# Four graph layers on one core: edge networks moved beside the first scatter, wide records, sums by feature

## The chip, the core and the metric

One core of a Trainium2 chip. It has five engines with instruction queues of their own: TensorE (PE, matrix products; its weight loads are listed as PEld), VectorE (DVE), ScalarE (ACT), GpSimd (POOL) and SyncE (SP, which only issues transfers). They meet at semaphores: an instruction can wait until a counter has reached a value, and all that stands behind it in the same queue waits too. Sixteen DMA engines move data; a transfer is issued from the queue of one engine. The metric is the device time of one execution in microseconds, the median of several.

## What is computed

Four layers of message passing on a graph with 3125 nodes and 50000 edges. A node has 160 features: 64 scalars `s` and 32 vectors of three components `v`. In each layer an edge reads the row of its source node, makes a message, the messages are summed by target node, and a map of the sums is added to the node's row, which is then normalised. Layers 0 and 3 sum over `src` and read rows of `dst`; layers 1 and 2 (the filter layers) sum over `dst` and read rows of `src`. The core of layer 1:

```python
hid = jax.nn.silu(edge_scalars @ fc_w1 * _inv(R))     # edge network, 64 -> 64
w = hid @ fc_w2 * _inv(FC_HID)                        # 64 -> 224: a filter for each edge
w1, w2, w3, w4, w5 = jnp.split(w, [64, 128, 160, 192], axis=-1)
es = h_s[edge_src];  ev = h_v[edge_src]               # gathered rows (after a linear map)
m_s1 = w1 * es * e0
m_s2 = w4 * jnp.einsum('eci,ei->ec', ev, e1) * _inv(3)
m_v1 = (w2 * es)[:, :, None] * e1[:, None, :]
m_v2 = w3[:, :, None] * ev * e0[:, :, None]
m_v3 = w5[:, :, None] * jnp.cross(ev, e1[:, None, :]) * _inv(2)
agg_s = jax.ops.segment_sum(mid_s, edge_dst, num_segments=n) * inv_nn
agg_v = jax.ops.segment_sum(mid_v, edge_dst, num_segments=n) * inv_nn
o_s = agg_s @ lin2_ws * a * _inv(S_MID)               # map of the sums
```

Layer 2 is of the same kind with 16 edge inputs, filters of 192 numbers, no cross product, and a mean instead of a sum (so it needs the count of edges of each node).

## The kernel before

Nodes stand in 25 tiles of 128 (`NT`). Edges are sorted by the tile of their target and padded so that each tile has whole groups of 256 (`GROUP`, two columns of 128, `TPG` = 2); there are 220 groups (`NG`). The stages follow each other with a barrier of all engines between them.

**First stage** (L340 to L450). SP loads the keys, DVE computes for every edge its place in the order by `src` (`order_parts`, L135): for each of 25 tiles (buckets) a mask over 391 columns (L202), a running count (the scan of L206), a product (L214) and a sum into `q` (L218). POOL fills blocks of empty records, and SP writes them to DRAM as the initial contents of `rec_s` (6 words a record) and `rec_d` (86 words).

**Second stage** (L453 to L502). POOL sends the small records to their places in `rec_s`: 391 indirect transfers, one for each column of 128 edges (`small_scatter`, L262). Beside it DVE sorts by `dst` in the same way, and SP, ACT and DVE put the wide records into `rec_lin` in the order of the edges (`rows_in_order`, L270): 64 + 16 edge inputs, 4 edge attributes, index and place.

**Layer 0** (`product_layer`, L564). Its gather loop runs over the 220 groups: POOL gathers two columns of rows (L660), DVE makes the one-hot matrix of places and two products (L739 to L745), ACT copies and scales by the distance (L700 to L705), PE sums with the message as weights and the one-hot matrix as moving operand, 5 blocks of 128 features x 2 columns (L794), and DVE adds the result to `acc` (L769). It stands there by feature: [128 features, 5, node]. The contraction after it runs on PE and DVE, and beside it POOL scatters the wide records from `rec_lin` to `rec_d` (`wide_scatter`, L316): parts of 12 columns in two buffers, loaded by SP, each reloaded when its scatters have landed.

**Layers 1 and 2** (`filter_layer`, L1054) have three stages. In the pre-map the nodes' rows are turned, mapped and stored to DRAM; ACT issues the weight loads (L1094), SP the row stores (L1163). In the filter loop over 220 groups SP loads the group's records (L1194) and POOL gathers rows (L1204). PE turns the edge inputs (L1323), ACT copies them out (L1215), PE makes the first layer (L1330), ACT the silu (L1221), PE the filters (L1335), all of it `LEAD` = 4 groups ahead. DVE makes the one-hot matrix (L1264) and the products of rows and filters, the filters read from PSUM (L1274 to L1290), two groups ahead; ACT scales by the edge attributes (L1228 to L1233); PE sums with the one-hot matrix as weights (L1339, L1341), so that the sums stand by node; DVE adds them to `acc` (L1302, L1304). In the post-map the sums are staged, turned on PE, copied out and mapped (L1450 to L1462), a tile at a time.

The order of ACT and PE in a filter loop is written out by hand. ACT's body for group g (L1237): scale the first column of g+1, copy out the inputs of g+4, scale the second column of g+1, silu of g+4. PE's body (L1344): turn the inputs of g+4, filters of g+3, then (once ACT has scaled g) the sums of g, with the first layer of g+4 between its two columns. In every loop DVE's body for g builds g+2 and then evicts g.

Of the kernel before, what the change touches and what calls it, by code (L numbers as in the profile page):

```python
# [34 lines left out]
WS, WD = 6, 86  # L35
D_E64, D_E16, D_E4, D_IDX, D_LOC = 0, 64, 80, 84, 85
# [7 lines left out]
RSLOTS = 8  # L44
DEEP = 16
# [7 lines left out]
def build(nc, t, out):  # L53
# [39 lines left out]
    with top:  # L93
# [36 lines left out]
        bval = sb(early, "bval", [P, NT + 1])  # L130
        tri = sb(early, "tri", [P, P])
        ones_sq = sb(early, "ones_sq", [P, P])


        def order_parts(k, sc):  # L135
# [5 lines left out]
            masks = [sb(sc, f"mask{i}{n}", [P, EJ]) for i in range(2)]  # L141
            cums = [sb(sc, f"cum{i}{n}", [P, EJ]) for i in range(2)]
            mask, cum = masks[0], cums[0]
            prod = sb(sc, "prod" + n, [P, EJ])
# [7 lines left out]
            before = ps(sc, "before" + n, [P, NT])  # L152
            total = ps(sc, "total" + n, [P, NT])
# [4 lines left out]
            b_mask, b_cum, b_prod, b_q = (sem(f"{a}{n}") for a in ("b_mask", "b_cum", "b_prod", "b_q"))  # L158
# [3 lines left out]
            def on_tensor(pe):  # L162
                pe.wait_ge(counted, NT)
                nc.tensor.matmul(before[:], tri[:], counts[:], start=True, stop=True).then_inc(summed, 1)
                nc.tensor.matmul(total[:], ones_sq[:], counts[:], start=True, stop=True).then_inc(summed, 1)

            def on_vector(dve):
# [14 lines left out]
                for b in range(NT):  # L182
                    wait(dve, counted, b - 1)
                    nc.vector.tensor_scalar(masks[b % 2][:], kt[:], float(b), None, ALU.is_equal, ALU.add,
                                            accum_out=counts[:, b:b + 1]).then_inc(counted, 1)
# [3 lines left out]
                link(nc.vector.tensor_scalar(tot, total[:], float(GROUP - 1), None, ALU.add))  # L189
# [6 lines left out]
                link(nc.vector.tensor_tensor(off, before[:], base, ALU.add))  # L196


                def mark(b, slot):
                    wait(dve, b_cum, b - 1)  # L200
                    wait(dve, b_prod, b - 1)
                    nc.vector.tensor_scalar(masks[slot][:], kt[:], bval[:, ds(b, 1)], None, ALU.is_equal).then_inc(b_mask, 1)  # L202

                def count(b, slot):
                    dve.wait_ge(b_mask, b + 1)
                    nc.vector.tensor_tensor_scan(cums[slot][:], ones[:], masks[slot][:], small[:, 4, ds(b, 1)], ALU.mult, ALU.add).then_inc(b_cum, 1)  # L206

                def body(b, slot, turn):
                    more = not (isinstance(b, int) and b == NT - 1)
                    if more:  # L210
                        mark(b + 1, (slot + 1) % 2)
                    dve.wait_ge(b_cum, b + 1)
                    wait(dve, b_q, b)
                    nc.vector.tensor_tensor(prod[:], masks[slot % 2][:], cums[slot % 2][:], ALU.mult).then_inc(b_prod, 1)  # L214
                    if more:
                        count(b + 1, (slot + 1) % 2)
                    dve.wait_ge(b_prod, b + 1)
                    nc.vector.tensor_tensor(q[:], q[:], prod[:], ALU.add).then_inc(b_q, 1)  # L218
                mark(0, 0)
                count(0, 0)  # L220
                steps(dve, NT, 6, body, tail=1)
                dve.wait_ge(b_q, NT)

                dve.wait_ge(ramp_ready, 1)
                link(nc.vector.tensor_copy(pos[k][:], q[:]))
                link(nc.vector.tensor_scalar(part_i[:], pos[k][:], P - 1, None, ALU.bitwise_and))
                link(nc.vector.tensor_copy(mask[:], part_i[:]))
                link(nc.vector.tensor_scalar(part_i[:], pos[k][:], 7, None, ALU.arith_shift_right))
                link(nc.vector.tensor_copy(cum[:], part_i[:]))
                link(nc.vector.scalar_tensor_tensor(q[:], mask[:], float(T), cum[:], ALU.mult, ALU.add))  # L230
                link(nc.vector.tensor_copy(ramp_f[:], ramp_g[:]))
                link(nc.vector.tensor_copy(pos[k][:], q[:]))
# [15 lines left out]
            return on_gpsimd, on_tensor, on_vector, groups_on_vector  # L248


        def small_scatter():

            sent = [sem(f"scattered_s{h}") for h in range(2)]
            BATCH = 16

            def on_gpsimd(pool):
                count = [0, 0]
                for c in range(EJ):
                    rows, h = P if c < JF else ELAST, c // BATCH % 2
                    if c % BATCH == 0:  # L260
                        wait(pool, sent[h], 16 * count[h])
                    pool.indirect_dma_start(rec_s, bass.IndirectOffsetOnAxis(pos["s"][0:rows, c:c + 1].bitcast(U32), 0),  # L262
                                            small_rec["s"][0:rows, c, :], None).then_inc(sent[h], 16)
                    count[h] += 1
                for h in range(2):
                    pool.wait_ge(sent[h], 16 * count[h])
            return on_gpsimd


        def rows_in_order(sc):  # L270

            W = 26
            firsts = list(range(0, JF, W))
            e64b = [sb(sc, f"e64b{h}", [P, W, 64]) for h in range(2)]
            e16b = [sb(sc, f"e16b{h}", [P, W, 16]) for h in range(2)]
            rowsb = [sb(sc, f"rowsb{h}", [P, W, WD]) for h in range(2)]
            attr_in = [sem(f"attr_in{h}") for h in range(2)]
            stored = [sem(f"rows_stored{h}") for h in range(2)]
            attr_placed, small_placed, last_col = sem("attr_placed"), sem("small_placed"), sem("last_column")

            def on_sync(sp):
                def load(i):
                    wait(sp, attr_placed, i - 1)
                    for name, b in (("edge_attr_64", e64b), ("edge_attr_16", e16b)):
                        body = t[name][0:P * JF, :].rearrange("(p j) w -> p j w", j=JF)
                        sp.dma_start(b[i % 2][:], body[:, firsts[i]:firsts[i] + W, :]).then_inc(attr_in[i % 2], 16)
                for i in range(2):
                    load(i)
                for name, col, w in (("edge_attr_64", D_E64, 64), ("edge_attr_16", D_E16, 16)):
                    sp.dma_start(rec_lin[0:ELAST, JF, col:col + w], t[name][P * JF:E, :]).then_inc(last_col, 16)  # L290
                for i in range(len(firsts)):
                    sp.wait_ge(attr_placed, i + 1)
                    sp.wait_ge(small_placed, i + 1)
                    sp.dma_start(rec_lin[:, firsts[i]:firsts[i] + W, :], rowsb[i % 2][:]).then_inc(stored[i % 2], 16)
                    if i + 2 < len(firsts):
                        load(i + 2)
                sp.dma_start(rec_lin[0:ELAST, JF, D_E4:WD], small_rec["d"][0:ELAST, JF, :]).then_inc(last_col, 16)
                for h in range(2):
                    sp.wait_ge(stored[h], 16 * len(firsts[h::2]))
                sp.wait_ge(last_col, 48)  # L300

            def on_scalar(act):
                for i in range(len(firsts)):
                    act.wait_ge(attr_in[i % 2], 32 * (i // 2 + 1))
                    wait(act, stored[i % 2], 16 * (i // 2))
                    nc.scalar.copy(rowsb[i % 2][:, :, D_E64:D_E64 + 64], e64b[i % 2][:])
                    nc.scalar.copy(rowsb[i % 2][:, :, D_E16:D_E16 + 16], e16b[i % 2][:]).then_inc(attr_placed, 1)
# [1260 lines left out]
```

## Time and profile before

| | us |
|---|---|
| median of three runs | 4566.4 (4556.2 to 4567.9) |
| profiled execution | 4580.8 |
| its span, first to last instruction | 4579.1 |

| engine | busy us | share |
|---|---|---|
| PE | 3605.1 | 79% |
| DVE | 3230.3 | 71% |
| POOL | 2569.6 | 56% |
| PEld | 2312.5 | 51% |
| ACT | 2182.3 | 48% |

The shares are means over stages that differ. Busy time of an engine counts only where what ends a stage hangs on it, so the stages have to be read one by one. Matmuls overlap in the array and their ends are modelled: the duration of one is longer than what it adds to a stream. A float32 matmul stands in the trace as two records, a transpose as one. The granted clock is 1.00 at 2.4 GHz and 0.50 at 1.2 GHz.

### The profile page before, as it was taken

What the parts mean: (1) busy time and instruction counts of PE and PEld (TensorE: products, weight loads), DVE (VectorE), ACT (ScalarE), POOL (GpSimd) and SP (SyncE); (2) the same over time, 40 slices, a digit from 0 to 9 for tenths busy, and PEclk for the clock granted to TensorE, in tenths of its full rate; (3) what the DMA queues carried; (4) which work ended last, traced back from release to release, by engine and by line L of the source; (5) the groups of instructions that cost most, each with busy time, mean ns of one, the idle gap of its engine ahead of it and who ended that gap; (6) DMA issues with size and microseconds to landing.
All of it is one profiled execution on the core that took longest, in us unless ns stands there. A gap on an engine that the chain in (4) does not pass through costs nothing. (4 is left out here: it accounts for less than half of the span.)

```text
span 4579.1 us, 79001 instructions
## 1 busy us (share of the span) xinstructions
PE 3605.1 (79%) x19423; PEld 2312.5 (51%) x19423; DVE 3230.3 (71%) x7033; ACT 2182.3 (48%) x8080; POOL 2569.6 (56%) x2565
## 2 busy tenths in 40 slices
PE   0000049999899996999999959999995999978887
PEld 0000049999522223666666834444455999952223
DVE  9510047777577774899999748888876777758887
ACT  0110026666400002988888529999972666640000
POOL 2777767777577772666666116666633777730000
PEclk9999999999999996999999759999986999999998
DMA  6430022222422221333333112233333222269996
GB/s 229 152 124 3 2 65 65 64 65 65 58 71 70 72 60 35 75 74 75 76 75 74 22 29 63 62 63 61 63 38 75 70 69 69 69 96 218 218 224 140
DMA packets 317899, 377.52 MB, mean 82 GB/s; under 512 B 137560, under 2 KB 271986, under 8 KB 315474
## 3 DMA queue, kind: packets, MB, share of 16 engines
q1 hardware_dynamic: 206242, 212.85, 18.6%
q0 software_dynamic: 109504, 162.74, 16.4%
q8 instruction: 56, 0.92, 0.1%
q10 hardware_dynamic: 2032, 0.47, 0.0%
q14 instruction: 65, 0.53, 0.0%
HBM read 309.34 MB, written 66.52 MB: 82 GB/s over the span
## 5 line engine op out<-in xcount | busy, mean ns | idle before, releaser
L794 PE MATMUL psa<-oh,msg 128*128 128x128 f32 x8800 | 1047.9, 278 | 647.0 <-ACT msg L705 598.9
L794 PEld LDWEIGHTS psa<-oh,msg 128*128 128x128 f32 x8800 | 1010.2, 193 | 680.0 <-issue 623.4
L1204 POOL DMA_INDIRECT rowb<-h_rows,recb x880 | 899.0, 1022 | 608.8 <-DVE prod L1274 278.1
L1339 PE MATMUL psa<-msg,oh 128*128 128x320 f32 (+1 forms) x1760 | 736.2, 500 | 0.7 <-DVE acc L1302 0.5
L660 POOL DMA_INDIRECT rowb<-in_x,recs x440 | 436.0, 991 | 147.1 <-issue 130.5
L660 POOL DMA_INDIRECT rowb<-h_rows,recs x440 | 422.1, 959 | 155.4 <-issue 132.9
L262 POOL DMA_INDIRECT rec_s<-small_rec_s,pos_s x391 | 388.8, 994 | 127.4 <-issue 127.4
L335 POOL DMA_INDIRECT rec_d<-stage,pos_d x391 | 375.5, 960 | 146.8 <-issue 118.8
L700 ACT COPY msg<-rowb 128x128 f32<-128x128 f32 x440 | 129.5, 294 | 666.0 <-DMA rowb<-in_x,recs 430.8
L743 DVE TENSOR_TENSOR msg<-rowb,recs 128x384 f32<-128x384 f32 x440 | 245.7, 558 | 264.4 <-DMA rowb<-h_rows,recs 146.8
L1228 ACT ACTIVATE msg<-prod,recb 128x160 f32<-128x160 f32 x880 | 376.3, 428 | 112.8 <-DVE prod L1274 79.3
L1335 PE MATMUL psw<-fc,hid 128*128 128x448 f32 (+1 forms) x880 | 389.9, 525 | 2.9 <-ACT hid L1221 2.9
L1230 ACT ACTIVATE msg<-prod,recb 128x96 f32<-128x96 f32 x1320 | 391.6, 359 | 0.0
L1339 PEld LDWEIGHTS psa<-msg,oh 128*128 128x128 f32 x1760 | 300.4, 190 | 170.7 <-issue 83.2
L769 DVE TENSOR_TENSOR acc<-psa,acc 128x640 f32 x440 | 360.2, 819 | 23.1 <-PE psa L794 22.2
L1274 DVE TENSOR_TENSOR prod<-psw,rowb 128x192 f32<-128x192 f32 (+1 forms) x1320 | 356.2, 325 | 0.0
L1233 ACT ACTIVATE msg<-prod,recb 128x32 f32<-128x32 f32 x1320 | 321.5, 307 | 0.0
L705 ACT ACTIVATE msg<-rowb,recs 128x96 f32<-128x96 f32 x880 | 316.3, 359 | 0.0
L1341 PE MATMUL psb<-msg,oh 128*128 128x320 f32 x880 | 309.2, 433 | 0.0
L704 ACT ACTIVATE msg<-rowb,recs 128x64 f32<-128x64 f32 x880 | 297.9, 338 | 0.0
L953 DVE TENSOR_TENSOR zb<-bc,a1r 128x1344 f32<-128x1344 f32 x168 | 254.9, 1552 | 57.6 <-PE bc L977 34.0
L1302 DVE TENSOR_TENSOR acc<-psa,acc 128x320 f32 (+1 forms) x440 | 245.5, 558 | 52.3 <-PE psa L1339 32.2
(275 smaller groups left out, 5566.4 us busy)
## 6 DMA issues: line engine op xcount, KB each, us to landing
xsb<-x_turned SPq DMA_DIRECT2D x140, 336.0 KB, 11.7
xsb<-x_turned SPq DMA_DIRECT2D x224, 168.0 KB, 11.4
rec_d<-empty_d SPq DMA_DIRECT2D x20, 946.0 KB
recb<-rec_d SPq DMA_DIRECT2D x220, 86.0 KB
rec_lin<-rowsb SPq DMA_DIRECT2D x15, 1118.0 KB, 7.1
stage<-rec_lin SPq DMA_DIRECT2D x32, 516.0 KB
rowb<-h_rows,recb POOLq DMA_INDIRECT x880, 2.7
e64b<-in_edge_attr SPq DMA_DIRECT2D x15, 832.0 KB
```

Of the source, the lines that this page charges most:

```text
L262: pool.indirect_dma_start(rec_s, bass.IndirectOffsetOnAxis(pos["s"][0:rows, c:c + 1].bitcast(U32), 0), small_rec["s"][0:rows, c, :], None) ...
L335: pool.indirect_dma_start(rec_d, bass.IndirectOffsetOnAxis(pos["d"][0:rows, c:c + 1].bitcast(U32), 0), stage[h][0:rows, k, :], None).then_ ...
L660: pool.indirect_dma_start(rowb[g % DEEP][:, k, :], None, rows, bass.IndirectOffsetOnAxis(recs[:, TPG * g + k, S_IDX:S_IDX + 1].bitcast(U32 ...
L769: nc.vector.tensor_tensor(a, psa[slot % 2][:, 0:A_W].rearrange("p (b q) -> p b q", b=5), a, ALU.add).then_inc(evac_done, 1)
L794: last = nc.tensor.matmul(b[:, q * P:(q + 1) * P], m[:, k, q * P:(q + 1) * P], o[:, k, :], start=(k == 0), stop=(k == TPG - 1), skip_group ...
L1204: pool.indirect_dma_start(rowb[slot][:, k, :], None, h_dram, bass.IndirectOffsetOnAxis(recb[slot][:, k, D_IDX:D_IDX + 1].bitcast(U32), 0)) ...
L1228: last = nc.scalar.activation(m[:, k, 0:C], pr[:, k, 0:C], ACT.Copy, scale=rb[:, k, D_E4:D_E4 + 1])
L1230: last = nc.scalar.activation(m[:, k, 352 + 96 * i:448 + 96 * i], pr[:, k, 224 + 2 * NV * i:320 + 2 * NV * i], ACT.Copy, scale=rb[:, k, D_ ...
L1233: last = nc.scalar.activation(m[:, k, 352 + NV * i:384 + NV * i], pr[:, k, 224 + NV * i:256 + NV * i], ACT.Copy, scale=rb[:, k, D_E4 + 1 + ...
L1274: return nc.vector.tensor_tensor(dst, w[:, :, wcol:wcol + NV].unsqueeze(2).broadcast_to([P, TPG, m, NV]), x_, ALU.mult)
L1335: nc.tensor.matmul(psw[slot % 2][:, 0:TPG * NW], hid[slot % 2][:], fc2[:], start=True, stop=True).then_inc(fc2_done, 1)
L1339: last = nc.tensor.matmul(psa[b][:, 0:WA], oh[slot % SLOTS][:, k, :], msg[slot % SLOTS][:, k, 0:WA], start=st, stop=en)
```

## The change

Five things are changed together.

1. **Edge networks.** Both layers of layer 1's network and the first layer of layer 2's are evaluated in the second stage, in `rows_in_order`, for 196 pairs of columns, in the order of the edges, on PE, ACT and DVE. The results go into the records: 224 filters of layer 1 (two of their parts already times `e0`), 4 attributes, index, place and the 64 hidden numbers of layer 2. A record grows from 86 to 294 words. The empty records are written to `rec_d` in layer 0's gather loop and no longer in the first stage; `wide_scatter` moves parts of 7 columns.
2. **Filter loops.** Layer 1's has no edge network left. Layer 2's turns the 64 hidden numbers of both columns (`turn_hid`), ACT copies them out (`turn_out`), PE makes the filters. The filters of layer 1 are read from the record in SBUF.
3. **Sums by feature.** The messages are the weights and the one-hot matrix moves, as in layer 0: 5 (layer 1) or 4 (layer 2) blocks of 128 features; the accumulator stands by feature.
4. **Maps.** The post-map uses the accumulator's blocks as weights, five or four matmuls a tile, with the weights of the map laid out in `wp`; nothing is turned or staged. Differences of the cross product and sums of the dot product go into the signs and repeats of those weights, which SP loads in the pre-map (20 and 19 transfers) and ACT scales.
5. **Sort.** Masks of all buckets are kept. The order is made for the first 96 columns (`EDGE`), with a scan and a predicated copy for each bucket; the small scatter starts, and DVE does the other 295 columns beside it (`rest_on_vector`); POOL waits for them at column 96.

The core of the diff:

```diff
-WS, WD = 6, 86
+WS, WD = 6, 294
+EDGE = 96
...  order_parts: one bucket
+                def number(b):
+                    wait(dve, merged, b - 2)
+                    to = firsts[:, b, :] if h == 0 else cums[b % 3][:, a:z]
+                    start = small[:, 4, b:b + 1] if h == 0 else firsts[:, b, EDGE - 1:EDGE]
+                    nc.vector.tensor_tensor_scan(to, ones[:, a:z], masks[:, b, a:z], start, ALU.mult, ALU.add).then_inc(counted_on, 1)
+                def merge(b):
+                    dve.wait_ge(counted_on, b + 1)
+                    wait(dve, merged, b)
+                    nc.vector.copy_predicated(q[:, a:z], masks[:, b, a:z].bitcast(U32), ...).then_inc(merged, 1)
...  rows_in_order: PE and ACT, pair j
+                for j in range(NP):
+                    if j + 2 < NP:
+                        turn(j + 2)          # two transposes
+                    if j + 1 < NP:
+                        layer1(j + 1)        # two matmuls, 128 columns
+                    layer2(j)                # one matmul, 448 columns
...
+                for j in range(NP):
+                    if j + 2 < NP:
+                        copy_turned(j + 2)
+                    if j + 1 < NP:
+                        silu(j + 1)
+                    place(j)
...  wide_scatter
-            COLS = 12
+            COLS = 7
...  layer 0, SP in the gather loop
+                                sp.wait_ge(empty_ready, 1)
+                                for i in range(T // EMPTY):
+                                    sp.wait_ge(agg_done, 2 * i + 1)
+                                    sp.dma_start(rec_d[...][:, i * EMPTY:(i + 1) * EMPTY, :], empty_d[:]).then_inc(cleared_d, 16)
...  filter loop, ACT (one_l is layer 1)
+                            def turn_out(g, slot):
+                                act.wait_ge(turned, g + 1)
+                                wait(act, filtered, g - 1)
+                                nc.scalar.copy(hidT[slot % 2][:], psT[slot % 2][:, 0:P]).then_inc(turned_out, 1)
+
+                            def body(g, slot, turn):
+                                if not one_l and (not isinstance(g, int) or g + LEAD < NG):
+                                    turn_out(g + LEAD, slot + LEAD)
                                 act.wait_ge(prod_ready, g + 1)
                                 wait(act, agg_done, g - (SLOTS - 1))
...                              six activations, the last one:
                                 last.then_inc(scaled, 1)
...  filter loop, PE
+                            def turn_hid(g, slot, turn):
                                 pe.wait_ge(rec_in[slot], (turn + 1) * 16)
+                                wait(pe, turned_out, g - 1)
...                              for both columns: matmul of the hidden numbers with ident
+                                last.then_inc(turned, 1)
...
                             def body(g, slot, turn):
+                                if not one_l:
+                                    if not isinstance(g, int) or g + LEAD < NG:
+                                        turn_hid(g + LEAD, (slot + LEAD) % RSLOTS, turn + (slot + LEAD) // RSLOTS)
+                                    if not isinstance(g, int) or g + LEAD - 1 < NG:
+                                        filters(g + LEAD - 1, slot + LEAD - 1)
+                                    pe.wait_ge(pads_ready, g + 1)
+                                pe.wait_ge(prod_ready, g + 1)
+                                pe.wait_ge(scaled, g + 1)
                                 wait(pe, evac_done, g - 1)
+                                for q in range(NQ):
+                                    for k in range(TPG):
+                                        last = nc.tensor.matmul(b[:, q * P:(q + 1) * P], m[:, k, MB + q * P:MB + (q + 1) * P], o[:, k, :],
+                                                                start=(k == 0), stop=(k == TPG - 1), skip_group_check=True)
+                                last.then_inc(agg_done, 1)
...  post-map, PE
+                            for t_ in range(NT):
+                                wait(pe, taken, t_ - 3)
+                                for q in range(NQ):
+                                    last = nc.tensor.matmul(pO[t_ % 4][:, 0:NO], acc[:, q, t_ * P:(t_ + 1) * P], wp[:, q, :], start=(q == 0), stop=(q == NQ - 1))
                                 last.then_inc(mapped, 1)
```

## Rows read from the trace of the kernel before

**Rows 1.** Stages: length; PE, PEld, DVE, ACT, POOL busy (count); clock, DMA share, GB/s.
```profile
0.00:91.00 91.00, 1.05 (x4) 0.92 (x4) 84.78 (x182) 4.26 (x3) 11.82 (x20) 1.00 0.69 263
91.00:612.00 521.00, 1.05 (x4) 0.93 (x4) 107.22 (x251) 30.33 (x30) 388.84 (x391) 1.00 0.19 66
612.00:1200.00 588.00, 522.14 (x4486) 508.03 (x4487) 444.27 (x933) 366.86 (x1414) 435.98 (x440) 0.99 0.32 68
1200.00:1722.00 522.00, 505.71 (x2294) 151.92 (x2293) 369.90 (x251) 43.16 (x67) 375.55 (x391) 0.99 0.23 67
...
1813.00:2570.00 757.00, 749.52 (x3080) 499.78 (x3080) 684.53 (x1981) 663.45 (x2421) 459.44 (x440) 0.99 0.32 73
2570.00:2635.00 65.00, 61.04 (x300) 60.63 (x300) 38.36 (x225) 17.67 (x52) 0.00 (x0) 0.52 0.00 0
2729.00:3403.00 674.00, 665.03 (x2200) 321.93 (x2200) 544.41 (x1326) 609.35 (x2421) 439.56 (x440) 0.98 0.33 61
3403.00:3466.00 63.00, 60.83 (x300) 59.67 (x300) 35.81 (x178) 15.98 (x50) 0.00 (x0) 0.52 0.00 0
```

**Rows 2.** Timeline, first gather loop: start, length, engine, line, instruction, [idle before it, releaser].
```profile
1196.27 0.36 ACT L705 ACTIVATE msg<-rowb,recs 128x96 f32<-128x96 f32 x1
1196.77 2.47 PE L794 MATMUL psa<-oh,msg 128*128 128x128 f32 x20 [0.83 <-ACT msg L705]
```

**Rows 3.** Timeline of the second filter loop, PE and the ACT instruction after it.
```profile
3002.05 0.38 PE L1323 MATMUL psT<-ident,recb 128*16 128x128 f32 x2
3003.77 0.48 PE L1330 MATMUL psH<-eT,fc 64*128 64x128 f32 x2
3004.29 0.28 ACT L1221 ACTIVATE hid<-psH 128x128 f32<-128x128 f32 x1
3005.26 0.81 PE L1335 MATMUL psw<-fc,hid 128*128 128x384 f32 x2
```

**Rows 4.** Timeline of the first filter loop, ACT.
```profile
2199.89 0.51 ACT L1215 COPY eT<-psT 64x128 f32<-64x128 f32 x2
2200.43 0.43 ACT L1228 ACTIVATE msg<-prod,recb 128x160 f32<-128x160 f32 x1
2200.76 0.89 ACT L1230 ACTIVATE msg<-prod,recb 128x96 f32<-128x96 f32 x3
```

**Rows 5.** PE alone in short stretches: length, busy (records), granted clock, DMA, GB/s.
```profile
852.10:855.50 3.40, 1.65 (x14) 0.97 0.26 72
855.50:858.90 3.40, 3.40 (x18) 0.53 0.23 59
858.90:862.40 3.50, 3.50 (x35) 1.00 0.23 60
1176.40:1200.20 23.80, 17.65 (x143) 1.00 0.89 50
```

**Rows 6.** Small scatter (L262) in stretches: length, POOL busy (transfers), clock, DMA, GB/s.
```profile
120.00:180.00 60.00, 47.95 (x40) 1.00 0.02 2
180.00:262.00 82.00, 58.17 (x61) 1.00 0.98 366
...
280.00:606.00 326.00, 245.58 (x256) 1.00 0.03 3
```

**Rows 7.** Gathers, same columns: L660 in layer 0's loop, L1204 in layer 1's.
```profile
700.00:800.00 100.00, 76.19 (x79) 1.00 0.26 65
...
2200.00:2300.00 100.00, 63.28 (x60) 1.00 0.32 75
```

**Rows 8.** Timeline of the first stage, DVE: the scans.
```profile
29.94 0.21 DVE L193 TENSOR_TENSOR_SCAN small_s<-ones_s,small_s 128x25 f32<-128x25 f32 x1
...
33.04 1.02 DVE L206 TENSOR_TENSOR_SCAN cum_s<-ones_s,small_s,mask_s 128x391 f32<-128x391 f32 x1
...
35.24 1.02 DVE L206 TENSOR_TENSOR_SCAN cum_s<-ones_s,small_s,mask_s 128x391 f32<-128x391 f32 x1
```

**Rows 9.** Timelines of POOL and SP at the wide scatter's last reload.
```profile
1702.87 0.96 POOL L335 DMA_INDIRECT rec_d<-stage,pos_d  x1 [0.30 <-issue]
...
1705.12 0.33 SPq L331 DMA_DIRECT2D stage<-rec_lin  x1
```

## What I predict, and how it is worked out

> **What bounds the kernel now.** I read the busy times by stage first [rows 1], then the order in time of the engines inside the two filter loops [rows 2 to 4], then the granted clock [rows 5], and last the rate of POOL's transfers [rows 6, 7]. What to see in [rows 1]: no engine bounds the whole span, each stage has its own limit. Sorting (0 to 91 us) is DVE, 84.8 of 91 us. From 91 to 612 POOL issues 391 small scatters and all else lies in their shade. The first gather loop (612 to 1200) is POOL again, with PE close behind. From 1200 to 1722 PE is busy 506 of 522 us while POOL scatters the wide records. The two filter loops (757 and 674 us) are PE: 750 and 665 us busy. So a filter loop gets faster by what leaves PE, as long as the engines still run beside each other; work put into the shade of POOL before 612 is free while it stays shorter than POOL.
>
> **The change, part by part.** I sum against the profiled execution, 4580.8 us with a span of 4579.1; it is 14.4 us above the median of the runs (4566.4), so I put the sum on the median.
>
> *Sort in two parts.* One bucket costs 2.20 us now, from scan to scan, 1.02 of it the scan of 391 columns; a scan of 25 costs 0.21 [rows 8]. By the line through these two, 96 columns cost 0.37. The predicated copy that replaces three operations is in no row: its bounds are 0 and the 1.18 us that those three take (2.20 - 1.02); I take 0.2, near the smallest DVE row. A bucket of the first part then costs some 0.5 us (overlap included), 25 of them 13 instead of 55 us, and the closing operations, a quarter as wide, some 2 us less: the first scatter starts near 47 us instead of 91.
>
> What takes over is POOL. A small scatter costs 1.50 us while DVE sorts (40 in 60 us), 1.34 while the DMA engines are 98% busy (61 in 82) and 1.27 alone (256 in 326) [rows 6]. DVE has 107 us of work in this stage now [rows 1]; the rest of the first order adds 31 (25 buckets of 295 columns at 1.1, and the closing), the second order saves 11, and 20 (group table, constants) come after the rows: DVE sorts beside POOL for 107 us, until 154. In 107 us POOL issues 71; the other 320 at 1.34 end at 47 + 107 + 429 = 583, against 607 now. **Term: -24 us** (-44 if all go at 1.27; the other end is the third rival).
>
> *Edge networks in that shade.* In a stream a PE record of 128 columns costs 0.12 us (20 take 2.47 [rows 2]). For each of 196 column pairs PE makes two transposes (one record each), two matmuls of 128 columns (two records each) and one of 448 (0.87, from 0.81 for 384 [rows 3]): 0.24 + 0.48 + 0.87, some 1.65 us with the gaps; one by one, with their ends, they would take 0.38 + 0.96 + 0.87 = 2.2. ACT has six copies of about 0.21 to 0.26 [rows 4], DVE one. So 196 x 1.65 = 323 us, and 404 if each part of five pairs waits 2 us for its load behind a 1.5 MB store (at 2.2 a pair 431). That starts at 154 and ends, with the 20 us that DVE has left, between 497 and 578 (605): hidden under POOL's 583 but for the worst case, +22. The traffic, 75 MB, fits: the DMA engines moved 366 GB/s there [rows 6]. If the cover is gone, every us of rows counts.
>
> *Clearing of the wide records*, 66 MB, moves from the first stage into the first gather loop. At 366 GB/s it is 181 us of the engines, 0.31 of the 588 us, where they are 0.32 busy now [rows 1]. Sixteen row buffers stand between the gathers and their use. **0** (to +15).
>
> *Wide scatter.* SP reloads a buffer when its last scatter has landed: 1.3 us after POOL has issued it (1703.8 to 1705.1 [rows 9]); issue (0.33) and a load of 1 MB, 3 us at 366 GB/s and as an estimate 2.5 to land, make it 7.1, against the 8.8 us, 7 x (0.96 + 0.30), that POOL needs for the other buffer. Hidden, narrowly. **+3** for the longer first load; +60 if each of 56 parts waited 1 us.
>
> *First filter loop.* PE loses the transposes, both layers and keeps ten 128-column sums, the very set of 20 records that the first gather loop runs: 2.47 us [rows 2]. DVE: one-hot, seven products and an eviction of 640 columns, some 2.45; ACT six activations, 2.1. POOL: two gathers, 1.25 each where DVE is light, as in the first gather loop (79 in 100 us), 1.67 in a filter loop, there mostly held back by DVE [rows 7]. Nothing waits in a ring: DVE is two groups ahead, ACT works on a group as soon as its products stand. With four engines between 2.1 and 2.5 I take 2.7 a group (2.5 to 3.05): 220 x 2.7 + 12 for filling = 606 against 757. **-151** (-195 to -75).
>
> *Second filter loop.* Here the change adds a wait that forms a ring. ACT's body for group g now begins with the copy of the turned hidden rows of g+4, and only then scales group g. That copy waits for PE's turn of g+4, which stands in PE's body g, behind the sums of g-1; these wait for ACT's scaling of g-1. Queued behind ACT's wait is the scaling of g itself, for which PE's sums of g wait. So ACT scales while PE has only the small filter matmul to do, and PE sums while ACT stands. Before, ACT scaled group g+1 in body g, one group ahead, and nothing closed. One turn of the ring: ACT's end to PE's start 0.14 (1196.63 to 1196.77); 16 records of sums and 4 of the turn, which is the same stream of 20 at 128 columns, 2.47 [rows 2]; PE's end to ACT's start 0.04 (3004.25 to 3004.29 [rows 3]); the copy 0.25 (half of 0.51); six activations of 96 columns, three of which take 0.89, so 0.27 apart and 0.36 for the last: 1.69 [rows 4]. Sum 4.6 us; the filter matmul (0.81 [rows 3]) fits beside ACT. 216 x 4.6 + 4 x 2.5 + 14 for filling = 1018 against 674. **+344** (4.3 to 5.0 a group: +279 to +430).
>
> *Maps without turning.* A tile needs ten fp32 records of 192 columns, half of 384, so 10 x 0.2 = 2.0 us or less, in place of 2.5 (63 us for 25 tiles); in the second, eight of 161 and one count: 42 us instead of 63. **-34** for both [rows 1]; +30 if both stay at the lower clock, at which they run now (0.52).
>
> *The pre-maps* issue 20 and 19 weight loads on SP, 0.33 us each or more [rows 9], ahead of the row stores; ACT issues six and one fewer. **0** (-3 to +6).
>
> Sum: -24 + 0 + 3 - 151 + 344 - 34 = **+138 us**, so 4566 + 138 = 4704.
>
> The granted clock is the one thing the ring could change. At the end of the first gather loop PE worked 17.65 of 23.8 us, in bursts of 2.47 us like the ring's, and kept the full 2.4 GHz; at 855 us, after 1.65 us of work in 3.4, it was granted 1.2 GHz for a while [rows 5]. The ring's idle stretch, partly filled by the filter matmul, looks more like the former, so I take the full clock.
>
> **The rivals.** (1) *The ring doesn't bind*, and the result is faster. This decides if PE's sums of g-1 don't hold back the turn of g+4, or ACT's part is far shorter than the activations in [rows 4]. Then the second loop goes by PE alone: 2.47 + 0.7 = 3.1 a group, 220 x 3.1 + 14 = 696, +22 instead of +344: 4382 us. Against it: both engines work in order, and the waits can be read off the code.
>
> (2) *The ring at half clock.* PE's part doubles, 4.94: 7.06 us a turn, 216 x 7.06 + 34 = 1559, +541 on the forecast: 5245. For it: the slices at 855 us, 18 records in 3.4 us instead of 35 [rows 5]. The Trainium skill, "TensorE: Matmul & The Clock Gate" (A second HAM failure mode: psum-queue depth-cycling), says that frequent small idle times between groups of matmuls make the clock swing between its two levels; by that rule this rival would hold in part. The trace disagrees where it shows such bursts: granted clock 1.00 from 1176 to 1200 us.
>
> (3) *The edge networks show.* They run where PE had been idle; if PE stays at 1.2 GHz, a pair costs 3.3 us, 196 pairs 647, and 154 + 647 + 20 = 821 replaces 583: +238, 4942 us. Against it: the filter loops, with the same mix of transposes and matmuls and PE as their limit, run at 0.98 and 0.99 [rows 1].
>
> (4) *The port.* The products of the first filter loop read their filters from SBUF instead of PSUM. A scatter cost 1.50 us beside the busiest DVE [rows 6]; at that price two gathers make 3.0 a group, 220 x 0.3 = +66: 4770 us. The Trainium skill, "SBUF — State Buffer" (Who interferes with whom), states that DVE operations with two inputs in SBUF contend with GpSimd for one pair of ports; the first gather loop, whose products are of that kind, shows nothing of it [rows 7].
>
> **How the numbers follow.** Forecast 0.69, rival 1 0.08, rival 2 0.06, rival 3 0.07, rival 4 0.10. The time is the forecast's, 4704. The forecast's own range is 4600 (ring 4.3, first loop 2.5, all hidden) to 4850 (ring 5.0, loop 2.8, wide scatter late); to leave out no more than 2 in 10 it is widened to rival 3: 4600 to 4950. A difference of 0.3% (14 us) is what a measurement can tell from none. Faster 0.08 (rival 1), within it 0.03 (the ring at 4.0 with the first loop at 2.5), slower 0.89.
>
> **What would show it.** The second filter loop: groups 4.6 us apart, ACT idle until the turn's matmul, PE idle until ACT's last scaling, PE's clock near 1.0. The first filter loop: about 600 us, no engine over 95% busy. First scatter near 47 us, gather loop's start near 590. The prediction is wrong if the second filter loop takes under 800 us or its clock is at 0.5, if DVE's rows end after POOL's scatters, or if POOL waits for stage loads in the wide scatter.

## The result, and the profile after

The changed kernel takes 4966.4 us (median; 4961.3 to 4975.1) against 4562.7 for the kernel before, measured beside it: a ratio of 1.089, 95% interval 1.086 to 1.091. The sign was forecast, the size was not: 4704 was predicted, with a range that ended at 4950. The profiled execution has a span of 4968.6 us, 389.5 more than the one of before.

The first view is the profile by stage: stretch, length, then busy time (count) of PE, PEld, DVE, ACT and POOL, granted clock, DMA share, GB/s. It answers to [rows 1].

```profile
0.00:45.00 45.00, 1.05 (x4) 0.93 (x4) 39.40 (x134) 4.84 (x4) 10.54 (x19) 1.00 0.40 106
45.00:150.00 105.00, 11.99 (x34) 7.53 (x34) 100.83 (x261) 5.98 (x23) 83.36 (x72) 1.00 0.05 10
150.00:559.00 409.00, 407.70 (x969) 233.47 (x970) 47.84 (x150) 155.27 (x726) 305.23 (x320) 1.00 0.36 115
559.00:825.00 266.00, 241.49 (x570) 137.42 (x569) 44.94 (x136) 91.87 (x430) 0.54 (x2) 0.96 0.31 111
825.00:1434.00 609.00, 532.32 (x4537) 514.36 (x4537) 448.99 (x931) 380.92 (x1448) 446.58 (x440) 0.97 0.60 175
1434.00:1936.00 502.00, 495.90 (x2242) 145.24 (x2242) 366.55 (x245) 28.92 (x34) 374.52 (x391) 1.00 0.70 232
...
2041.00:2670.00 629.00, 545.02 (x4400) 519.78 (x4400) 535.10 (x1758) 444.93 (x1320) 472.86 (x440) 0.97 0.57 139
2670.00:2713.00 43.00, 40.86 (x250) 40.60 (x250) 11.24 (x26) 1.65 (x2) 0.00 (x0) 1.00 0.01 1
2803.00:3810.00 1007.00, 717.20 (x4836) 521.25 (x4836) 536.48 (x1540) 409.98 (x1539) 418.43 (x440) 0.99 0.23 51
3811.00:3852.00 41.00, 38.93 (x243) 38.68 (x243) 18.51 (x54) 0.00 (x0) 0.00 (x0) 0.84 0.00 1
```

Two stretches stand out. From 559 to 825 POOL has nothing left to scatter (0.54 us busy), and PE works 241 of 266 us: the edge networks have come out from under POOL. From 2803 to 3810 no engine is busy for more than 717 of 1007 us: the second filter loop is held by waits.

The sum by stretches, each from the first instruction of one stage to the first of the next (the sums of a filter loop: to the start of their last record), in the two profiled executions:

| stretch | before | after | forecast | measured |
|---|---|---|---|---|
| start to first gather of layer 0 | 620.5 | 824.9 | -24 | +204 |
| first gather loop | 597.8 | 609.7 | 0 | +12 |
| wide scatter, norm, pre-map | 597.3 | 606.3 | +3 | +9 |
| first filter loop | 752.3 | 628.8 | -151 | -123 |
| maps and norm up to the second filter loop | 164.5 | 133.0 | part of -34 | -32 |
| second filter loop | 668.9 | 1005.6 | +344 | +337 |
| maps and norm up to the last gather loop | 105.5 | 83.3 | part of -34 | -22 |
| the rest | 1072.3 | 1077.0 | 0 | +5 |

One row is wrong by 228 us, and the whole miss is 252 (390 against 138). The other rows differ by 28 at most.

The wrong row first. The timeline of PE in the edge networks (start, length, engine, line, instruction):

```profile
402.06 0.42 PE L374 MATMUL psT<-ident,e64b 128*128 128x128 f32 x1
402.27 0.42 PE L375 MATMUL psT<-ident,e16b 128*32 128x128 f32 x1
402.48 0.63 PE L380 MATMUL psH<-eT,fc1a 128*128 128x128 f32 x2
403.05 0.79 PE L381 MATMUL psH<-fc1b,eT 32*128 32x128 f32 x2
403.77 1.86 PE L387 MATMUL psw<-fc2a,hid 128*128 128x448 f32 x2
405.42 0.42 PE L374 MATMUL psT<-ident,e64b 128*128 128x128 f32 x1
```

A column pair takes 405.42 - 402.06 = 3.36 us and PE has no gap in it. The prediction had 1.65 to 2.2. That is about twice what was reckoned; the second layer alone shows 1.86 us, not 0.87. The stage table says clock 1.00 for this stretch, but the trace records its first change of the clock only near 800 us, and ahead of the first recorded change the column shows 1.00, here against the records. The records themselves have to be read. The kernel before has the same matmul, 448 columns, in its first filter loop, and there it stands at either level (two lines of its timeline, then two stretches of that loop):

```profile
1817.65 1.86 PE L1335 MATMUL psw<-fc,hid 128*128 128x448 f32 x2 [0.73 <-ACT hid L1221]
...
1906.47 0.92 PE L1335 MATMUL psw<-fc,hid 128*128 128x448 f32 x2
```

```profile
1816.00:1831.50 15.50, 11.75 (x24) 5.58 (x25) 6.48 (x20) 5.47 (x18) 11.84 (x13) 0.50 0.33 81
1900.00:1960.00 60.00, 60.00 (x250) 40.23 (x249) 55.64 (x162) 53.58 (x197) 35.72 (x36) 1.00 0.32 76
```

1.86 us is that matmul at 1.2 GHz (granted 0.50), 0.92 at 2.4 GHz. No record of the second layer in the edge networks is shorter than 0.84 us (two of them make up the 1.86); a later run that raises the clock has them at 0.54. So PE did the edge networks at 1.2 GHz from the first pair to the last.

The second filter loop, one turn of it in the changed kernel:

```profile
2819.44 2.02 PE L1465 MATMUL psa<-oh,cm 128*128 128x128 f32 x16 [1.12 <-DVE cm L1413]
2821.39 0.44 PE L1444 MATMUL psT<-ident,recb 128*64 128x128 f32 x4
2821.76 0.91 PE L1450 MATMUL psw<-fc,hidT 128*128 128x384 f32 x2
2821.88 0.27 ACT L1346 COPY hidT<-psT 128x128 f32<-128x128 f32 x1 [2.58 <-PE psT L1444]
2822.04 1.70 ACT L1368 ACTIVATE cm<-cm,recb 128x96 f32<-128x96 f32 x6
...
2823.99 1.24 PE L1465 MATMUL psa<-oh,cm 128*128 128x128 f32 x9 [1.32 <-ACT cm L1368]
```

This is the ring as forecast. ACT stands 2.58 us until PE has turned the rows of a later group, then copies (0.27) and scales (1.70); PE does the filter matmul meanwhile, stands 1.32 us for the last scaling, and sums. A turn is 2823.99 - 2819.44 = 4.55 us (4.6 predicted). The first line names DVE as what PE waited for: its instruction ended 0.03 us after ACT's last scaling. It belongs to a group two ahead, for which these sums don't wait; the next run shows that it is ACT's order that counts.

### The profile page after: what moved, and what is told of

The parts are those of the page before. It is cut to its first block and busy times, and to the rows that moved or that the text cites. A ratio compares the mean times of both kernels' runs of the same rounds, so it can differ in the third digit from the quotient of the medians.

```text
span 4968.6 us, 85995 instructions
## 1 busy us (share of the span) xinstructions
PE 4068.6 (82%) x24851; PEld 2873.1 (58%) x24851; DVE 3071.7 (62%) x6941; ACT 1962.3 (39%) x7177; POOL 2574.0 (52%) x2563
## 5 line engine op out<-in xcount | busy, mean ns | idle before, releaser
L1465 PE MATMUL psa<-oh,cm 128*128 128x128 f32 x7920 | 992.0, 282 | 379.5 <-DVE cm L1396 204.1
L1465 PEld LDWEIGHTS psa<-oh,cm 128*128 128x128 f32 x7920 | 930.9, 194 | 533.1 <-issue 511.2
L1368 ACT ACTIVATE cm<-cm,recb 128x160 f32<-128x160 f32 (+1 forms) x2640 | 818.8, 390 | 188.3 <-DVE cm L1405 183.4
L779 POOL DMA_INDIRECT rowb<-in_x,recs x440 | 446.7, 1015 | 399.2 <-DMA recs<-rec_s 265.5
L1425 DVE TENSOR_TENSOR acc<-psa,acc 128x640 f32 (+1 forms) x440 | 331.3, 753 | 433.2 <-PE psa L1465 431.8
L407 DVE TENSOR_TENSOR rowsb<-psw,e 128x192 f32<-128x192 f32 x196 | 70.0, 358 | 575.8 <-ACT rowsb L358 575.8
L387 PE MATMUL psw<-fc2a,hid 128*128 128x448 f32 x392 | 364.3, 1034 | 36.8 <-DVE rowsb L407 36.8
L1346 ACT COPY hidT<-psT 128x128 f32<-128x128 f32 x220 | 58.6, 266 | 595.9 <-PE psT L1444 595.9
L1123 PE MATMUL ps_s<-zb,wss 128*64 128x448 f32 x896 | 242.0, 575 | 24.8 <-DVE zb L1076 24.8
L1383 DVE TENSOR_TENSOR oh<-iota,recb 128x256 f32<-128x256 f32 x440 | 185.0, 420 | 62.6 <-issue 36.9
```

The source lines that it names most:

```text
L387: nc.tensor.matmul(psw[j % 2][:, 0:TPG * 224], hid[j % 2][:], fc2a[:], start=True, stop=True).then_inc(layer2_done, 1)
L779: pool.indirect_dma_start(rowb[g % DEEP][:, k, :], None, rows, bass.IndirectOffsetOnAxis(recs[:, TPG * g + k, S_IDX:S_IDX + 1].bitcast(U32 ...
L1368: last = nc.scalar.activation(to, parts[i], ACT.Copy, scale=rb[:, k, E4 + 1 + i:E4 + 2 + i])
L1425: nc.vector.tensor_tensor(a, psa[slot % 2][:, 0:MW].rearrange("p (b q) -> p b q", b=NQ), a, ALU.add).then_inc(evac_done, 1)
L1465: last = nc.tensor.matmul(b[:, q * P:(q + 1) * P], m[:, k, MB + q * P:MB + (q + 1) * P], o[:, k, :], start=(k == 0), stop=(k == TPG - 1), ...
```

## The experiments

**Open the ring.** One edit in ACT's body of the filter loops:

```diff
 def body(g, slot, turn):
-    if not one_l and (...g + LEAD < NG):
-        turn_out(g + LEAD, slot + LEAD)
     act.wait_ge(prod_ready, g + 1)
     ...
     last.then_inc(scaled, 1)
+    if not one_l and (...g + LEAD < NG):
+        turn_out(g + LEAD, slot + LEAD)
```

> The changed kernel with one edit: in the second filter loop ACT scales group g before it copies the turned hidden rows of g+4, not after. Nothing else. Ring theory (4.55 us a group in the changed kernel because PE's sums of g and ACT's scaling of g+1 can't overlap): the ring is open, a group costs 3.1 us (16 records of sums and 4 of the turn 2.47, filter matmul 0.7), the loop falls from 1006 to about 700 us, total 4966 - 306 = about 4660. Rival (the loop is held by POOL's gathers or the row loads, and ACT and PE only follow): nothing to gain from the order, 4.4 us a group or more, total above 4920.

4623.7 us (ratio to before 1.012, 1.008 to 1.016): 343 less. One turn of the loop in its timeline:

```profile
3000.90 0.44 PE L1444 MATMUL psT<-ident,recb 128*64 128x128 f32 x4
...
3001.39 0.27 ACT L1346 COPY hidT<-psT 128x128 f32<-128x128 f32 x1 [1.13 <-PE psT L1444]
3001.86 1.70 ACT L1366 ACTIVATE cm<-cm,recb 128x96 f32<-128x96 f32 x6 [0.21 <-issue]
...
3002.02 1.95 PE L1465 MATMUL psa<-oh,cm 128*128 128x128 f32 x16
...
3003.90 0.44 PE L1444 MATMUL psT<-ident,recb 128*64 128x128 f32 x4
```

The same instructions with the same lengths, but ACT's scaling (3001.86 to 3003.56) now lies beside PE's sums (3002.02 to 3003.97), and a group takes 3.00 us. From 2900 to 3300 us, the changed kernel and then this one:

```profile
2900.00:3300.00 400.00, 282.57 (x1919) 205.41 (x1918) 214.20 (x616) 163.78 (x616) 165.86 (x175) 1.00 0.21 52
```

```profile
2900.00:3300.00 400.00, 400.00 (x2941) 325.76 (x2940) 325.01 (x937) 251.20 (x937) 257.31 (x268) 1.00 0.35 79
```

PE is busy without a gap, against 282.57 of 400 us. The ring alone cost 343 us. The total is 36 us under the 4660 expected, since a group takes 3.00 us and not 3.1; the loop takes 666 us, about as long as the one of the kernel before (669).

**Cost more on ACT, with the ring and without.** The third scaling of each tile is cut into three pieces, four instructions more a group.

```diff
-last = nc.scalar.activation(to, parts[i], ACT.Copy, scale=...)
+for b in [None] if one_l or i < 2 else range(3):
+    ...one block of 32 columns each
```

> The changed kernel; in the second filter loop the third scaling of each tile is cut into three pieces of 32 columns, so that ACT has four instructions more a group, about 0.15 to 0.22 us each, 0.6 to 0.9 in all. The ring theory: every us of ACT is a us of the group, 4.55 becomes 5.2 to 5.4, the loop grows by 130 to 195 us. Rival (ACT only waits for others): no change, 1006 us.

> The same four instructions more on ACT, in the kernel where ACT scales before it copies the turned rows. The ring theory: with the ring open ACT has 1.1 us to spare in each 3.0, so nothing changes: loop 665 us, total 4615 to 4632. If ACT were a bound in itself, the loop would grow here by 130 to 195 us too.

Each of the two was timed once. Without the ring: 4622.3 us, nothing. With it: 5447.6, which is 481 more and not 130 to 195. ACT's part grew as intended, from 1.70 to 2.44 us, so the group should have gone to 5.3. It went to 6.82 (timeline of the loop with the longer ACT part, then two stretches of it):

```profile
3505.21 0.44 PE L1446 MATMUL psT<-ident,recb 128*64 128x128 f32 x4
...
3505.86 2.44 ACT L1370 ACTIVATE cm<-cm,recb 128x96 f32<-128x96 f32 x10
...
3508.55 3.55 PE L1467 MATMUL psa<-oh,cm 128*128 128x128 f32 x16 [2.06 <-ACT cm L1370]
...
3512.03 0.44 PE L1446 MATMUL psT<-ident,recb 128*64 128x128 f32 x4
```

```profile
3505.21:3508.50 3.29, 1.28 (x7) 0.49 (x6) 2.44 (x7) 2.60 (x11) 0.16 (x1) 0.98 0.11 22
...
3508.60:3512.00 3.40, 3.40 (x16) 3.31 (x16) 0.00 (x0) 0.00 (x0) 1.63 (x2) 0.54 0.20 48
```

PE now waits 2.06 us instead of 1.32, and each time its sums then run at the lower clock (0.54 granted): 3.55 instead of 2.02 us. When they are done the clock is up again, for the small matmuls of the idle half (0.98). The missing 1.53 us are these. It is the prediction's second rival, the ring at the lower clock, in half of each turn: the changed kernel was at most 0.74 us of ACT work away from it.

**Raise the clock ahead of the edge networks.** One burst on PE at the seventh pair:

```diff
 for j in range(NP):
+    if j == 6:
+        for _ in range(24):
+            nc.tensor.matmul(psT[0][:, 256:512], ident[:], fc2a[:, 0:256], start=True, stop=True, ...)
     if j + 2 < NP:
         turn(j + 2)
```

> The changed kernel with one edit: PE runs 24 more matmuls of 256 columns in one go at the seventh column pair of the edge networks (their result is not used). Clock theory (PE works at 1.2 GHz through the whole stage, 3.37 us a pair with no gap): after the burst a pair costs 1.65 to 2.2 us, the last pair ends at 490 to 600 us instead of 801, POOL's last scatter near 560 takes over, the gather loop begins near 590 instead of 825, total about 4966 - 220 = 4746; if the clock falls back soon after the burst, a gain of only 10 to 100 us. Rival (the engines hand a pair around in a chain that sets 3.37 us at any clock): the burst costs its own 20 us, total 4966 to 4990.

> The edits of the two other runs together (ACT's order in the second filter loop, the burst ahead of the edge networks). If both theories hold the gains add, since the stages don't touch: 4966 - 306 - 220 = about 4440, 2.7% below the kernel before (4563). If only the ring holds 4660, if only the clock 4746.

> As the run with both edits, and 8 more matmuls of 256 columns on PE at every tenth column pair. If one burst is enough to raise the clock for the whole stage, this costs at most 8 x 0.55 x 19 = 84 us of PE time in the shade of POOL and changes nothing (4440). If the clock falls back between bursts after one alone, this run is faster than the one with a single burst by up to 200 us. If the clock isn't the cause, it is slower by 80 to 160.

With the burst alone 4967.4 us, nothing gained; with the opened ring and the burst 4631.8, against 4623.7 without. With a burst at every tenth pair besides, 4558.1. By the totals the first looks like a failed theory; its timeline says otherwise (PE, then two stretches):

```profile
163.87 12.40 PE L394 MATMUL psT<-fc2a,ident 128*128 128x256 f32 x48
...
177.06 1.02 PE L387 MATMUL psw<-fc2a,hid 128*128 128x448 f32 x2
...
178.86 1.02 PE L387 MATMUL psw<-fc2a,hid 128*128 128x448 f32 x2
...
187.88 1.02 PE L387 MATMUL psw<-fc2a,hid 128*128 128x448 f32 x2
191.41 0.39 PE L374 MATMUL psT<-ident,e64b 128*128 128x128 f32 x1 [2.50 <-DMA e16b<-in_edge_attr]
...
193.08 1.86 PE L387 MATMUL psw<-fc2a,hid 128*128 128x448 f32 x2
```

```profile
177.00:188.00 11.00, 11.00 (x51) 6.91 (x50) 2.25 (x7) 7.08 (x37) 8.26 (x9) 1.00 0.27 104
...
200.00:790.00 590.00, 590.00 (x1402) 338.06 (x1403) 66.60 (x210) 225.21 (x1052) 268.45 (x281) 0.50 0.35 116
```

After the burst a pair takes 178.86 - 177.06 = 1.80 us, as forecast; the seven pairs save 11 us, about what the burst itself costs (12.4). Then PE stands 2.50 us for the next part's attributes, and from there the clock is down for the remaining 590 us, though PE is busy in all of them. Now that a change has been recorded, the column says 0.50. The burst at every tenth pair raises it again and again, and the next part's load throws it back again: the last pair is placed at 731 us instead of 801.

**Take the stop away.** Four buffers for the attributes, and each load issued ahead of the row store instead of behind it:

```diff
-e64b = [... for h in range(2)]
+e64b = [... for h in range(NB)]      # NB = 4; e16b and the semaphores likewise
 for i, (c0, w) in enumerate(parts):
+    if i + NB < n_parts:
+        load(i + NB)
     sp.wait_ge(plain_placed, pairs_to[i + 1])
     ...
-    if i + 2 < n_parts:
-        load(i + 2)
```

> The kernel with both edits (ACT's order, one burst), and four buffers instead of two for the attributes of the edge networks, each load issued on SP as soon as PE has turned the part that had the buffer, ahead of the row store. In the run with one burst the clock rose, a pair cost 1.81 us for 7 pairs, and the clock fell back when PE stood 2.5 us for the next part's attributes. Theory (that stop is what throws the clock back): now PE never waits for a load, the clock stays up, 190 pairs x 1.81 + 177 = 521 us, POOL's last scatter at 567 takes over, the first gather at about 590 instead of 825; total 4632 - 235 = about 4395. Rival (the mix itself lets the clock fall after some time): between 4450 and 4632.

> ACT's order and the four attribute buffers, no burst and the transposes as they are. If the loads alone mattered, about 4395. If the clock has to be raised first, nothing changes against the run with ACT's order alone: 3.37 us a pair, 4615 to 4632, since at the lower clock PE waited for no load.

With burst and opened ring 4367.2 us: ratio to before 0.957, 0.954 to 0.959, the fastest of all; that is 28 less than expected, 17 of them because the gathers begin at 572.8 us and not near 590. Without the burst 4634.3 (timed once), nothing: at the lower clock PE had waited for no load. Both are needed here: the burst raises the clock and the buffers keep it. In the fast kernel the clock holds until the last pair, and the stage is POOL's again (a stretch, then the scatters, DVE's filter products and the gathers, with the shortest, median and longest in ns and the first and last start):

```profile
177.00:510.00 333.00, 333.00 (x1477) 208.35 (x1477) 70.98 (x222) 217.77 (x1108) 248.97 (x260) 1.00 0.60 210
```

```profile
L281 POOL DMA_INDIRECT rec_s<-small_rec_s,pos_s x391: 904/958/1938, 44.2 to 558.8; - x196
...
L411 DVE TENSOR_TENSOR rowsb<-psw,e x196: 258/358/360, 150.8 to 516.8; 128x192 f32<-128x192 f32 x195, 128x96 f32<-128x96 f32 x1
...
L783 POOL DMA_INDIRECT rowb<-in_x,recs x440: 942/946/13853, 572.8 to 1152.9; - x147
```

**Why the clock stays down: the transposes.** No burst; the two transposes of a pair written as ordinary matmuls with the identity.

```diff
-nc.tensor.transpose(psT[..], e64b[..], ident[:])
+nc.tensor.matmul(psT[..], e64b[..], ident[:], start=True, stop=True, ...)      # e16b likewise
```

> ACT's order and the four attribute buffers, no burst; the two transposes of each pair are written as ordinary matmuls with the identity (the same values). Theory (the clock stays at its lower level because the stage begins there and transposes let it stay there; where PE ran matmuls only, in the changed kernel's maps, it rose): the clock rises by itself, a pair costs 1.81 + 0.22 = 2.03 us, 150 + 196 x 2.03 = 548, POOL at 560 sets the end, total about 4395. Rival (it is not the transposes): the lower clock stays, a pair costs 3.37 + 0.42 = 3.8 us, total 4624 + 83 = 4707.

4428.7 us (0.969, 0.966 to 0.972), against 4634.3 with the transposes. The clock rises by itself within the first pairs and stays (two stretches, then the start of a pair):

```profile
150.00:170.00 20.00, 18.32 (x47) 10.27 (x47) 3.28 (x12) 5.61 (x26) 15.12 (x17) 0.55 0.22 79
170.00:609.00 439.00, 438.89 (x1874) 263.64 (x1874) 72.32 (x227) 242.71 (x1127) 290.89 (x304) 1.00 0.47 162
```

```profile
169.28 0.38 PE L375 MATMUL psT<-ident,e64b 128*128 128x128 f32 x2
169.59 0.41 PE L376 MATMUL psT<-ident,e16b 128*32 128x128 f32 x2
169.93 0.49 PE L381 MATMUL psH<-eT,fc1a 128*128 128x128 f32 x2
```

So the direction was right and the 4395 was not: a pair takes 2.33 us instead of 2.03, the last is placed at 609, and 48 us stay uncovered, since POOL's last scatter begins at 561. A turn written as a matmul takes 0.31 to 0.34 us from start to start, where a transpose at the same clock took 0.11; the expectation had put 0.11 more for each. The edit takes the transposes out and also puts two records more of ordinary matmul into each pair; which of the two lets the clock rise isn't separated. The Trainium skill, "TensorE: Matmul & The Clock Gate" (Part 4: PE-mode transpose), says that for transposes the higher level doesn't engage, since they don't count as PE work in the same way. The pair of runs with and without transposes (4429 and 4634) agrees for the rise. A level once raised isn't lost by them: in the 333 us above two of a pair's eight records are transposes, and the granted clock is 1.00.

**The forecast's own case.** Burst and buffers, with the ring left as it was changed.

> The changed kernel with the burst and the four attribute buffers, and with ACT's order as it was changed (the ring stands). This is the case that the prediction forecast: edge networks in POOL's shade, ring in the second filter loop. Forecast 4704. If the two causes are independent: 4367 + (4966 - 4624) = 4709. If the ring's price hung on what the other stage does, it lies away from both by more than 20 us.

4715.7 us (4702.8 to 4719.5), 12 from the 4704 of the prediction. So the sum comes out for the case it described, in part by luck, since errors cancel: in the profiled execution the start, the maps and the ring came out 23, 20 and 7 us better than forecast, the first filter loop 23 worse, the first gather loop and the wide scatter's stretch 7 each. The two costs add: 251 for the clock here, 343 for the ring, 599 for both together, 6 from their sum.

**What sets the first filter loop.** One gather a group after the first eight groups:

```diff
-for k in range(TPG):
+for k in range(TPG if not one_l or (isinstance(turn, int) and turn == 0) else 1):
     pool.indirect_dma_start(rowb[slot][:, k, :], ...)
...                              DVE waits for as many gathers as are issued
```

> The changed kernel; in the first filter loop only one of the two gathers of a group is issued after the first eight groups (the second half of the rows is left from these, so that messages of this loop are other ones). Theory (POOL's two gathers, 1.08 + 0.30 each = 2.75 us, set the pace of 2.83 us a group that was forecast as 2.7): the loop falls from 629 us to 560 to 580 (DVE 2.45 and PE 2.47 a group). Rival (DVE, PE or the chain between them set it): the loop stays within 610 to 630.

Timed once. The loop takes 558 us instead of 629, from its first gather to the start of its last record of sums. From 2100 to 2500 us, the changed kernel and then this one:

```profile
2100.00:2500.00 400.00, 357.55 (x2908) 340.49 (x2907) 353.73 (x1162) 293.81 (x872) 311.64 (x291) 0.98 0.56 145
```

```profile
2100.00:2500.00 400.00, 380.16 (x3206) 367.60 (x3206) 385.98 (x1284) 324.67 (x964) 224.76 (x160) 1.00 0.49 127
```

With two gathers no engine is full; with one DVE is, 386 of 400. POOL, which shows only 312 busy, sets the pace: 291 gathers in 400 us are 1.375 us each, 1.071 and the 0.30 between two, so 2.75 a group.

## Why the prediction was right and where it was wrong

*Edge networks in that shade: the step that failed.* The price of 1.65 to 2.2 us a pair was right at 2.4 GHz (1.80 measured), and so was the remark that a part may wait some 2 us for its load (2.50). What failed was the clock that was put in: the costs came from rows at 2.4 GHz, and PE ran the stage at 1.2. A pair took 3.36 us, the last was placed at 801 us, long after POOL's last scatter (558.5), and the stage came to +204 us instead of -24. That DVE's rows end after POOL's scatters was one of the prediction's own signs of being wrong. Rival 3 described the case, 3.3 us a pair and 154 + 647 = 801 us for the last, and came to 4942; it got a chance of 0.07 by one argument, that the filter loops run the same mix at 0.98 and 0.99 [rows 1]. But the filter loops also make the sums, and those figures are means over 757 and 674 us. In the first loop's first 16 us, before the first sums, turn and two layers alone stood in PE, and there the granted clock was 0.50 and the second layer took 1.86 us. The trace of before held a warning that the mean hid, though no proof: PE was busy for only 11.75 of those 15.5 us. The clock rose there after the sums came in and PE's gaps had closed; which of the two raised it isn't shown.

*The ring: right.* 4.55 us a group against 4.6, +337 against +344 us, removed by changing an order and nothing else.

*The clock in the ring: right, and narrowly.* It stayed at 0.99; another 0.74 us on ACT brought it down for the sums of each group. Rival 2 was a matter of margin, which the prediction didn't measure: it went by which of two stretches the ring looks like, so that the clock held was in part luck.

*The rivals were not exclusive.* The ring and the uncovered edge networks stand in different stages, so both could hold, and did. The range was built as if the worst of one were the end; rival 3's 4942 had its own spread in a range that ended at 4950. Two smaller sums don't come out of their terms either: the forecast's own end (ring 5.0, loop 2.8, wide scatter late) is 4704 + 86 + 22 + 57 = 4869 and not 4850, and the ring at 4.0 with the first loop at 2.5 gives 4530, which is faster and not within 14 us.

*Sort in two parts: right, and mis-sized.* First scatter at 44.6 us (47), DVE done at 150 (154). From then on 320 scatters went at (558.5 - 150) / 320 = 1.28 us, not at the 1.34 that was taken for scatters beside busy DMA engines [rows 6]: the DMA engines were 0.36 busy here, not 0.98. In the fastest kernel, where POOL sets this stage, the gather loop begins at 572.8 instead of 620.5, near the prediction's other end (-44).

*First filter loop: right in kind, 28 us short.* 2.83 us a group instead of 2.70. The term that was mis-sized is POOL's, 1.375 a gather instead of 1.25; rival 4 had named slower gathers beside a busy DVE, and put 1.50. Whether DVE or the busier DMA engines (0.57) lengthen them, no run separates. The DMA share alone doesn't account for it: POOL's transfers took 0.96 us apiece, without the 0.30 between two, in the wide scatter at a DMA share of 0.70 (374.52 us for 391), and with one gather a group, at 0.49 but with DVE busy 386 of 400 us, a gather took 1.40 (224.76 us for 160) instead of 1.07.

*Maps: right, more than forecast.* 43 and 41 us instead of 50 and 42, at a clock of 1.00 and 0.84 where the kernel before, with its turning, had 0.52 in both. That the turning was what kept it down there is not tested.

*Clearing and wide scatter:* +12 and +9 us, inside their bounds (+15 and +60). POOL did wait for loads in the wide scatter, another sign that the prediction had named, but the eight waits after the first load make 4.8 us. Nothing but the trace was read for these.

## What to carry to other kernels

A time taken from another stage holds for that stage's clock: find the same instruction at both levels in the trace, and ask what in the new stage would raise the clock, since here the work moved into PE's idle time started at the lower one and stayed there. When a change makes two engines wait for each other in turn, write down the ring with its durations; if it closes within a group, its sum is the group's time as long as the clock holds, and moving one instruction past another can open it. Rivals that live in different stages add, and the range has to hold their sum.

## What the hardware showed that was not expected

- PE, busy without a gap for 590 us with pairs of transposes and matmuls, was granted 1.2 GHz for all of it. The same stream of pairs, once the clock had been raised and with no stop for a load, kept 2.4 GHz for 333 us.
- After one stop of 2.50 us in that stream the higher level was gone, and the stream by itself never got it back.
- In the lengthened ring the clock changed twice in a group of 6.82 us: 0.54 in the 3.55 us of sums, 0.98 in the 3.3 us in which PE had 1.3 us of work, 0.75 in the mean from 2900 to 4250 us. 0.74 us more on ACT cost 2.27 us a group.
